# Two transformer layers on one core: the router's weights stand in the first stage, zeros are written in four parts, and three stage starts are split up

## The edit

In the first stage the router's weights are the standing operand and 512 tokens go past them; the logits, which come out as 8 lines, are copied out by ScalarE and transposed back by TensorE, one pipeline step later. Only the zeros of the first batch are written in the first stage; those of batches 1 to 3 are issued by SyncE at steps 0, 8 and 16 of the attention, and a send waits for its own batch's zeros alone. In `experts_l1` the first expert's weights are loaded, rounded and split in three parts with a semaphore each. In the scans only the halo of the shift buffer `u` is cleared, the state is cleared after the first split, and small preparations move between ScalarE, VectorE and GpSimd.

```diff
+def zero_batch(sp, buf0, zeros, batch, zeroed):
+    whole = ROWS0 // BATCH // ZERO_ROWS
+    for e in range(E0):
+        at = e * ROWS0 + batch * (ROWS0 // BATCH)
+        rows = lambda a, n: buf0[at + a * ZERO_ROWS:at + (a + n) * ZERO_ROWS, :].rearrange("(p r) d -> p (r d)", r=ZERO_ROWS)
+        sp.dma_start(rows(0, 112), zeros[0:112, :]).then_inc(zeroed[batch], 16)
+        sp.dma_start(rows(112, whole - 112), zeros[0:whole - 112, :]).then_inc(zeroed[batch], 16)
...
 def normalise_l0(...)
+        pF = [ps(f"pF{i}", [8, TILES, P]) for i in range(2)]
+        lines = [spare_room[...][0:8, at:at + R]... for at in (ZERO_ROWS * SENT, ZERO_ROWS * SENT + R)]
...
-                for n in range(rows0 // share):
-                    sp.dma_start(buf0[n * share:(n + 1) * share, :].rearrange("(p r) d -> p (r d)", r=ZERO_ROWS), zeros[0:part, :]).then_inc(zeroed, 16)
+                zero_batch(sp, buf0, zeros, 0, zeroed)
...
-                unrolled(6, ITEMS, (0, measure), (1, centre), (3, keep), (4, find_best), (5, find_which))
+                unrolled(7, ITEMS, (0, measure), (1, centre), (4, keep), (5, find_best), (6, find_which))
...
+                def keep_lines(it):
+                    act.wait_ge(lined.sem, lined.at(it.g))
                     act.wait_ge(routed.sem, routed.at(it.g - 2))
-                    nc.scalar.activation(xt[it.s][:], pT[it.s][:], ACT.Copy).then_inc(kept.sem, 1)
+                    nc.scalar.activation(lines[it.s][:], pF[it.s][:], ACT.Copy).then_inc(lines_kept.sem, 1)
...
                 def route_rows(it):
                     pe.wait_ge(kept.sem, kept.at(it.g))
+                    pe.wait_ge(lines_kept.sem, lines_kept.at(it.g - 2))
+                    for k in range(KD):
+                        i = t_.matmul(pF[it.s][:].rearrange("e t p -> e (t p)"), rw[:, k, :], xt[it.s][:, k, :], start=(k == 0), stop=(k == KD - 1))
+                    i.then_inc(lined.sem, 1)
+
+                def turn_back(it):
+                    pe.wait_ge(lines_kept.sem, lines_kept.at(it.g))
                     pe.wait_ge(logit.sem, logit.at(it.g - 2))
                     for n in range(TILES):
-                        for k in range(KD):
-                            i = t_.matmul(pL[it.s][:, n, :], xt[it.s][:, k, n * P:(n + 1) * P], rw[:, k, :], start=(k == 0), stop=(k == KD - 1))
+                        i = t_.transpose(pL[it.s][:, n, :], lines[it.s][:, n, :], env.ident[0:8, 0:8])
                     i.then_inc(routed.sem, 1)
...
-                unrolled(4, ITEMS, (1, turn), (2, route_rows))
+                unrolled(4, ITEMS, (1, turn), (2, route_rows), (3, turn_back))
...
 def attend_l0(...)
+                def empty_batch(it):
+                    if it.g % 8 == 0 and it.g < 24:
+                        zero_batch(sp, buf0, zeros, it.g // 8 + 1, zeroed)
+
-                unrolled(DEPTH, ITEMS, (9, store), (4, empty))
+                unrolled(DEPTH, ITEMS, (0, empty_batch), (9, store), (4, empty))
...
                 def send(it):
-                    if it.g == 0:
-                        pool.wait_ge(zeroed, 16 * (E0 * ROWS0 // (96 * ZERO_ROWS)))
+                    if it.g % (ITEMS // BATCH) == 0:
+                        pool.wait_ge(zeroed[it.g // (ITEMS // BATCH)], 16 * 2 * E0)
...
 def experts_l1(...)
                 def weights_high(it):
+                    if first(it):
+                        for n in range(3):
+                            dve.wait_ge(first_loaded[n], 16)
+                            v.tensor_copy(w[0][0][:, n], raw[0][:, n]).then_inc(first_high, 1)
...
                 def split(it):
+                    if first(it):
+                        for n in range(3):
+                            pool.wait_ge(first_high, n + 1)
+                            p.tensor_tensor(w[1][0][:, n], raw[0][:, n], w[0][0][:, n].bitcast(F32), ALU.subtract).then_inc(first_low, 1)
...
                 def up_products(it):
-                    pe.wait_ge(w_low.sem, w_low.at(it.g))
+                    if not first(it):
+                        pe.wait_ge(w_low.sem, w_low.at(it.g))
...
+                            if first(it) and f == 0:
+                                pe.wait_ge(first_low, n_w + 1)
...
 def mixer(...)
-                p.memset(state[:], 0.0).then_inc(made, 1)
-                p.memset(u[:], 0.0).then_inc(made, 1)
-                pool.wait_ge(made, 7)
+                p.memset(u[:, :, :, 0:HALO] if backward else u[:, :, :, P:W], 0.0).then_inc(made, 1)
                 for n, c in enumerate(COLUMNS):
+                    if n == 1:
+                        p.memset(state[:], 0.0).then_inc(made, 1)
                     pool.wait_ge(w_high, n + 1)
                     p.tensor_tensor(w[1][:, :, c], w_raw[:, :, c], w[0][:, :, c].bitcast(F32), ALU.subtract).then_inc(w_low, 1)
+                pool.wait_ge(made, 7)
...
-                        for place, to in zip(DT_BANKS, (grow, fade, whole)):
+                        for place, to in zip(DT_BANKS, (fade, grow)):
                             a.activation(to[:].rearrange("p t h -> p (t h)"), bank[place][:, 0:NT * NH], ACT.Exp).then_inc(dt_act, 1)
+                        for b in range(BATCH):
+                            i = a.activation(whole2[side(b), b // 2].rearrange("p t h -> p (t h)"),
+                                             bank[DT_BANKS[2]][side(b), b * TB * NH:(b + 1) * TB * NH], ACT.Exp)
```

More of the change, by code:

```diff
@@ L258, in join_on_tensor, with normalise_l0 @@
         i.then_inc(self.product, 1)
-def normalise_l0(nc, env, x, xn, mv, std1, logits, best, which, buf0, rows0, zeros, zeroed, router_w, rb_rows, first, attn_w, cols0, bo_rows):
+def normalise_l0(nc, env, x, xn, mv, std1, logits, best, which, buf0, rows0, zeros, zeroed, router_w, rb_rows, first, attn_w, cols0, bo_rows, spare_room):
     TILES = 4
@@ L277, in normalise_l0 @@
         pT = [ps(f"pT{i}", [P, KD, R]) for i in range(2)]
-        pL = [ps(f"pL{i}", [P, TILES, 8]) for i in range(2)]
+        pL = [ps(f"pL{i}", [P, TILES, 8]) for i in range(2)]; pF = [ps(f"pF{i}", [8, TILES, P]) for i in range(2)]
+        lines = [spare_room[:].rearrange("p a h t -> p (a h t)")[0:8, at:at + R].rearrange("e (t p) -> e t p", t=TILES)
+                 for at in (ZERO_ROWS * SENT, ZERO_ROWS * SENT + R)]
         x_loaded = [sem(f"x_loaded{i}") for i in range(ITEMS)]
@@ L285, in normalise_l0 @@
         turned, kept = Steps(sem("turned"), 1), Steps(sem("kept"), 1)
+        lined, lines_kept = Steps(sem("lined"), 1), Steps(sem("lines_kept"), 1)
         routed, logit, bests = Steps(sem("routed"), 1), Steps(sem("logit"), 1), Steps(sem("bests"), 1)
@@ L301, in _ @@
                 sp.wait_ge(zeros_set, 1)
-                part = 96
-                share = part * ZERO_ROWS
-                for n in range(rows0 // share):
-                    sp.dma_start(buf0[n * share:(n + 1) * share, :].rearrange("(p r) d -> p (r d)", r=ZERO_ROWS), zeros[0:part, :]).then_inc(zeroed, 16)
+                zero_batch(sp, buf0, zeros, 0, zeroed)
                 sp.wait_ge(weights_loaded, 48)
@@ L377, in keep_turned @@
                     act.wait_ge(turned.sem, turned.at(it.g))
+                    act.wait_ge(lined.sem, lined.at(it.g - 2))
+                    nc.scalar.activation(xt[it.s][:], pT[it.s][:], ACT.Copy).then_inc(kept.sem, 1)
+                def keep_lines(it):
+                    act.wait_ge(lined.sem, lined.at(it.g))
                     act.wait_ge(routed.sem, routed.at(it.g - 2))
-                    nc.scalar.activation(xt[it.s][:], pT[it.s][:], ACT.Copy).then_inc(kept.sem, 1)
-                kept.open(act)
-                unrolled(4, ITEMS, (2, keep_turned))
+                    nc.scalar.activation(lines[it.s][:], pF[it.s][:], ACT.Copy).then_inc(lines_kept.sem, 1)
+                for stage in (kept, lines_kept):
+                    stage.open(act)
+                unrolled(4, ITEMS, (2, keep_turned), (3, keep_lines))
             @block.tensor
@@ L399, in route_rows @@
                     pe.wait_ge(kept.sem, kept.at(it.g))
+                    pe.wait_ge(lines_kept.sem, lines_kept.at(it.g - 2))
[4 more added lines that the diff above has]
+                    pe.wait_ge(lines_kept.sem, lines_kept.at(it.g))
                     pe.wait_ge(logit.sem, logit.at(it.g - 2))
                     for n in range(TILES):
-                        for k in range(KD):
-                            i = t_.matmul(pL[it.s][:, n, :], xt[it.s][:, k, n * P:(n + 1) * P], rw[:, k, :], start=(k == 0), stop=(k == KD - 1))
+                        i = t_.transpose(pL[it.s][:, n, :], lines[it.s][:, n, :], env.ident[0:8, 0:8])
                     i.then_inc(routed.sem, 1)
-                for stage in (turned, routed):
+                for stage in (turned, lined, routed):
                     stage.open(pe)
-                unrolled(4, ITEMS, (1, turn), (2, route_rows))
+                unrolled(4, ITEMS, (1, turn), (2, route_rows), (3, turn_back))
```

(82 more changed lines are left out.)

## The computation

```python
x = L0_attn_x                       # 8192 tokens of 256
xn = _layernorm(x, axis=-1)
x = x + _L0_attn_ref(xn, ...) + _L0_ffn_ref(xn, ...)    # phase attention; 8 experts, best 2 of each token, capacity 614
xn = _layernorm(x, axis=-1)
x = x + _L1_attn_ref(xn, ...) + _L1_ffn_ref(xn, ...)    # scan forward and backward; 32 experts, best 1, capacity 320

# in _L0_ffn_ref
logits = jnp.einsum('btc,ce->bte', x, router_w) + router_b        # 256 -> 8
buf = jnp.zeros((E, expert_capacity, Cc), x.dtype)
expert_inputs = buf.at[ei.ravel(), pos.ravel()].add(xr)           # rows sent to their expert
# in _L1_ffn_ref
g = jnp.einsum('ech,ehf->ecf', buf, w_gate)
u = jnp.einsum('ech,ehf->ecf', buf, w_up)
y = jnp.einsum('ecf,efh->ech', jax.nn.silu(g) * u, w_down)
```

## Baseline

| | us |
|---|---|
| median of 3 runs | 3922.25 (3922.17 to 3926.52) |
| profiled execution's own time | 3917.47 |
| its span | 3915.8 |
| TensorE busy | 3604.8 (92%) |
| VectorE busy | 2434.0 (62%) |
| ScalarE busy | 1883.1 (48%) |
| GpSimd busy | 2224.8 (57%) |

### Its profile

How to read it: one execution, slowest core, us unless ns; L and a number is a source line. 1 busy time by engine, 2 the same in 40 slices (tenths; PEclk the granted TensorE clock), 3 DMA queues, 4 the chain that set the end, 5 groups by cost and what they waited for, 6 DMA issues and landing times. The chain is left out here.

```text
span 3915.8 us, 68396 instructions
## 1 busy us (share of the span) xinstructions
PE 3604.8 (92%) x20846; PEld 2970.9 (76%) x20848; DVE 2434.0 (62%) x4784; ACT 1883.1 (48%) x3420; POOL 2224.8 (57%) x1638
## 2 busy tenths in 40 slices
PE   8699979999999999999684999999979889999998
PEld 8466668888888888888453777777779767777776
DVE  6488844344443444443586777777755567777776
ACT  1478733333333333333345666666633465555554
POOL 2588837666666766665313555555558745554554
PEclk9899989999999999999656999999999989999999
DMA  9133332222222222221471111111146511111111
GB/s 313 50 97 110 100 94 53 51 45 52 55 54 43 54 50 43 64 32 26 124 238 53 56 54 56 60 55 59 40 151 210 160 45 55 54 55 59 56 49 38
DMA packets 299344, 304.92 MB, mean 78 GB/s; under 512 B 108584, under 2 KB 250090, under 8 KB 298980
## 3 DMA queue, kind: packets, MB, share of 16 engines
q1 hardware_dynamic: 177684, 244.16, 20.3%
q0 software_dynamic: 119808, 54.68, 7.6%
q10 hardware_dynamic: 1616, 3.15, 0.3%
HBM read 163.33 MB, written 137.89 MB: 77 GB/s over the span
## 5 line engine op out<-in xcount | busy, mean ns | idle before, releaser
L1203 POOL TENSOR_TENSOR m_ht_lo<-m_act,m_ht_hi 128x492 fp32r<-128x492 f32 x320 | 431.8, 1349 | 319.9 <-DVE m_ht_hi L1143 319.9
L1149 DVE SCALAR_TENSOR_TENSOR m_prod<-m_pH,m_cols,m_gate 128x492 f32<-128x492 f32 x320 | 233.5, 730 | 532.7 <-ACT m_gate L1252 416.2
L1218 POOL DMA_INDIRECT dram_res<-mf_decay_all,m_to_row x160 | 385.6, 2410 | 133.9 <-issue 82.4
L1252 ACT ACTIVATE m_gate<-m_pG,m_gate_bias 128x492 f32<-128x492 f32 x320 | 215.0, 672 | 484.2 <-PE m_pG L1323 480.7
L1342 PE MATMUL m_pO<-m_w_hi,m_ht_hi 128*123 128x256 f32 x1280 | 361.7, 283 | 1.5 <-issue 1.3
L1342 PE MATMUL m_pO<-m_w_lo,m_ht_hi 128*123 128x256 f32 x1280 | 359.4, 281 | 0.0
L1342 PE MATMUL m_pO<-m_w_hi,m_ht_lo 128*123 128x256 f32 x1280 | 359.0, 280 | 0.0
L2026 POOL TENSOR_TENSOR mb_seg_hi<-mb_da_hi,mb_upto 128x1024 fp32r<-128x1024 f32 x64 | 121.0, 1890 | 344.5 <-DVE mb_yz L2155 335.4
L2026 POOL TENSOR_TENSOR mf_seg_hi<-mf_da_hi,mf_upto 128x1024 fp32r<-128x1024 f32 x64 | 121.0, 1890 | 327.3 <-DVE mf_yz L2155 320.6
L1323 PE MATMUL m_pH<-m_xt_hi,m_w_hi 128*128 128x492 f32 x640 | 249.2, 389 | 6.7 <-issue 6.7
L1323 PE MATMUL m_pG<-m_xt_hi,m_w_hi 128*128 128x492 f32 x640 | 248.9, 389 | 0.0
(11 more groups left out here) (485 smaller groups left out, 11037.5 us busy)
## 6 DMA issues: line engine op xcount, KB each, us to landing
m_raw<-in_w_experts SPq DMA_DIRECT2D x32, 768.0 KB, 5.2
dram_buf<-mf_decay_all SPq DMA_DIRECT2D x41, 487.5 KB, 9.4
m_x_in<-dram_buf SPq DMA_DIRECT2D x40, 455.0 KB
dram_xt<-c_xt SPq DMA_DIRECT2D x32, 512.0 KB, 3.1
mf_xt<-dram_xt SPq DMA_DIRECT2D x64, 256.0 KB
mb_xt<-dram_xt SPq DMA_DIRECT2D x64, 256.0 KB, 2.6
dram_buf<-mf_decay_all SPq DMA_DIRECT2D x32, 320.0 KB
n_x_in<-in_x SPq DMA_DIRECT2D x16, 512.0 KB, 8.2
```

Source lines behind the costliest of these rows:

```text
L1149: v.scalar_tensor_tensor(out=prod[hc % 2][:], in0=pH[hc % 2][:], scalar=cols[:, 0, bass.ds(e, 1), hc:hc + 1].rearrange("p o c -> p (o c)") ...
L1203: p.tensor_tensor(ht[1][:, hc, :], act_f[hc % 2][:], ht[0][:, hc, :].bitcast(F32), ALU.subtract).then_inc(h_low.sem, 1)
L1218: pool.indirect_dma_start(res0[:, :], bass.IndirectOffsetOnAxis(ap=to_row[0:GP, it.lane % HELD, t:t + 1], axis=0), scaled_out[it.s][0:GP, ...
L1252: a.activation(gate[hc % 2][:], pG[hc % 2][:], ACT.Identity, bias=gate_bias[u][:, hc:hc + 1]).then_inc(gated.sem, 1)
```

## Forecast, written ahead of the run

TensorE paced the first stage at 5.01 us per group; VectorE would pace after the change. First stage 15 us plus starts 7 minus zeros 1 gave 21 us faster: 3901 us, range 3890 to 3912.

## On the chip

| | before | after |
|---|---|---|
| median of 6 runs, us | 3922.21 (3916.10 to 3926.52) | 3900.54 (3893.89 to 3900.98) |
| profiled execution's own time, us | 3917.47 | 3899.02 |
| its span, us | 3915.8 | 3897.2 |
| TensorE busy, us | 3604.8 | 3578.3 |

What follows compares the result with a forecast made beforehand.

Steps and rivals of the forecast that it cites:

- TensorE's time for a group: First stage: with the router's weights standing, TensorE needs some 3.5 us per group of four tiles, against a 5.01 us period.
- the way back: First stage, router: returning the logits costs TensorE an estimated 0.5 us per group.
- two matmuls of 512 columns cost about 1.03 us: First-stage router: two matmuls of 512 columns cost about the same as four full-precision ones of 256 columns, 1.03 us.
- the transposes keep their 1.95: First stage: unstated assumption that a group's transposes still take TensorE 1.95 us after the change.
- The pace and the stage's end: First stage: VectorE then paces at 4.33 us per group, and the end comes 8 + 7 = 15 us earlier.
- The last normalisation: First stage, VectorE: after twelve steady groups it ends about 8 us earlier than 83.40 us.
- The tail behind it: From last normalisation to the first stage's end: a single chain from transposes to index, about 7 us.
- a second holder of the stage's end: First stage: SyncE's zeros, issued until 89.28 us, no longer hold it; a quarter takes 15.4 us, over near 43 us.
- Zeros beside the attention: Attention: zeros issued there delay a store now and then, counted as 1 us lost.
- The rival: Attention: in-order SyncE puts 46 us of zeros before the stores, attention waits it all out, 3947 us; slower given 0.04.
- The other starts: Scan starts and first expert's split by thirds: 7 us gained in all, as not all lies on the path.
- 3.3 us of clearing in each scan: Scan start: clearing shift buffer and state ahead of GpSimd's first split costs about 3.3 us; most of it goes.

## Looking back

### Why the prediction was right in its total and wrong in steps

**The main cause.** In the traces of the two kernels 14.9 of the 18.6 us between them come from the first stage, and there from TensorE leaving the lower of its two clock levels (1.2 GHz, against 2.4), once SyncE's zeros no longer hold the stage's end as well. What shows the clock: with two wide matmuls that nobody reads added to every group of the old first stage, the kernel took 3921.6 us against 3926.2 of the kernel before (ratio 0.9985 [0.9974, 0.9996]). More work, less time: the eight transposes of a group fell from 1.95 to 1.07 us, and the narrow matmuls from 3.42 to 1.95. What shows that both halves are needed: the router's new form alone took 3923.9 against 3926.2 us (no difference resolved), as SyncE went on issuing zeros until 92.1 us with VectorE done at 81.7; the zeros in four parts alone left the stage's end where it was (3922.6 against 3926.2 us, and where these 3.6 us lie is open); the two together took 3909.4 us against 3924.0, 14.5 us less.

Of this clock the Trainium skill, in "TensorE: Matmul & The Clock Gate", Part 1 (The HAM clock gate), says: "the default state is throttled, and activity releases the throttle". This case's trace agrees in that added wide matmuls took the transposes from 1.95 to 1.07 us; before, TensorE had been busy for 20.00 of 20.00 us at the lower level.

**TensorE's time for a group: 3.5 us forecast, 3.38 measured, by two errors that cancel.** The forecast took 1.95 us for the transposes, 1.03 for two matmuls of 512 columns and 0.5 for the way back, a figure that no row carried. The trace has 1.09, 1.88 and 0.41. The 1.03 came from a row of four 256-column records that was read as four matmuls. But each of these full-precision matmuls leaves two records in the trace: two matmuls of 512 columns stand as four, and the sixteen narrow ones of the forecast are eight, as the loop over four tiles and two halves of the 256 features has it. At the lower level the two wide ones take 3.58 us, as the first group shows, no less than the eight narrow ones did with 3.42. With the transposes' 1.95 us that would be 5.53 us, an estimate from these rows, against 5.01 of the old group: fewer instructions alone would have saved nothing. The step that failed is "two matmuls of 512 columns cost about 1.03 us", and beside it the silent one that the transposes keep their 1.95. That the sum came out is luck.

**The pace and the stage's end: right, with offsetting sizes.** VectorE paces, as forecast, with 4.24 us for a group where 4.33 were forecast. The last normalisation ends 11.2 us earlier (72.25 instead of 83.40) where 8 were forecast: besides the faster pace, three of the first groups followed each other after 3.35 to 3.70 us, where 5.01 was the rule before. The tail behind it takes 10.1 us instead of the 7 forecast. The end comes 14.9 us earlier where 15 were forecast. That SyncE's zeros were a second holder of the stage's end was forecast and is shown: without moving them 5 of these 15 us remain.

**Zeros beside the attention: 1 us forecast, none seen.** The attention, from its first transpose to its last add, took 376.4 us before and 375.9 after; over eight kernels it took 375.9 to 378.3 with zeros beside it and 376.4 to 378.5 without. The rival, in which all 46 us of issues hold up the stores, had the order of SyncE right and overlooked the slack. SyncE's queue in the attention, kernel after:

```profile
256.24 0.36 SPq L488 DMA_DIRECT2D dram_res<-a_res  x1
...
257.17 0.58 SPq L133 DMA_DIRECT2D dram_buf<-mf_decay_all  x1
...
279.26 1.97 SPq L134 DMA_DIRECT2D dram_buf<-mf_decay_all  x1
281.34 1.51 SPq L488 DMA_DIRECT2D dram_res<-a_res  x1
...
284.10 0.99 SPq L488 DMA_DIRECT2D dram_res<-a_res  x1
...
288.18 0.36 SPq L488 DMA_DIRECT2D dram_res<-a_res  x1
...
298.84 0.36 SPq L488 DMA_DIRECT2D dram_res<-a_res  x1
```

A store due near 266.9 us, by the rhythm of 10.66 us, came at 281.34, some 14 us late; the next came at 284.10, some 6.5 us late, and the third was back in rhythm at 288.18. As the attention grew no longer, the result buffers held that much. The first two of the three batches were out before the first store, at 192.68.

**The other starts: 7 us forecast, 12.4 measured alone (7.8 to 17.7), and for another reason.** The forecast counted 3.3 us of clearing in each scan ahead of GpSimd's first split. That is off the path: after the change the split starts 1.2 us into the scan instead of 4.3, and the first product still comes at 7.2 us instead of 6.2, released by ScalarE's queue. In the traces of the two kernels the scans' first outputs come 6.4 and 3.0 us sooner after their starts, and the second experts' first product 1.3 us sooner after the forward scan's last output, of up to 3.7 forecast: GpSimd's split released it before, VectorE's low part of the rows (`m_xt_lo`) does after.

What the traces offer in the clearing's place is ScalarE. VectorE in the forward scan of the kernel before:

```profile
2109.41 7.11 DVE L2206 COPY mf_whole<-mf_whole 64x128 f32<-64x128 f32 x4
2116.55 2.34 DVE L2112 SCALAR_TENSOR_TENSOR mf_bank<-mf_u,mf_conv,mf_bank 128x512 f32<-128x512 f32 x3
2123.90 2.34 DVE L2112 SCALAR_TENSOR_TENSOR mf_bank<-mf_u,mf_conv,mf_bank 128x512 f32<-128x512 f32 x3 [5.01 <-ACT mf_bank L2252]
```

ScalarE in the same stretch, ahead of what VectorE waits for:

```profile
2119.42 1.76 ACT L2331 ACTIVATE mf_skip_c<-mf_rows 64x1 f32<-64x1 f32 x8
2121.22 1.28 ACT L2334 ACTIVATE mf_skip_d<-ident,mf_skip_c 128x128 f32<-128x128 f32 x4
```

And VectorE at the same place after the change, which makes `skip_c` at the scan's start and `skip_d` on GpSimd:

```profile
2103.11 2.34 DVE L2187 SCALAR_TENSOR_TENSOR mf_bank<-mf_u,mf_conv,mf_bank 128x512 f32<-128x512 f32 x3 [2.04 <-ACT mf_bank L2325]
```

In all twelve scans of the six kernels with the old start VectorE waits here 5.01 to 5.03 us, and 2.04 us in all four scans of the two kernels with the new one: 3.0 us less in each scan, about what the two preparations took together (1.76 + 1.28).

A second difference shows in some scans only, the four small copies on VectorE (7.11 us in the rows above). GpSimd beside them in the kernel before:

```profile
2108.87 2.38 POOL L2026 TENSOR_TENSOR mf_seg_lo<-mf_da_lo,mf_upto 128x1024 fp32r<-128x1024 f32 x1
...
2112.67 1.91 POOL L2026 TENSOR_TENSOR mf_seg_hi<-mf_da_hi,mf_upto 128x1024 fp32r<-128x1024 f32 x1
2114.52 1.90 POOL L2026 TENSOR_TENSOR mf_seg_lo<-mf_da_lo,mf_upto 128x1024 fp32r<-128x1024 f32 x1
```

The copies took 7.11 us together while GpSimd worked, and 0.97 us in the backward scan of the same execution. The view by tile has the shortest, the median and the longest of the forward four in ns:

```profile
L2206 DVE COPY mf_whole<-mf_whole x4: 219/1071/4655, 2109.4 to 2111.9; 64x128 f32<-64x128 f32 x4
```

After the change ScalarE writes the same data with its exponentials:

```profile
2096.00 1.11 ACT L2399 ACTIVATE mf_whole<-mf_bank 64x128 f32<-64x128 f32 x4
```

The Trainium skill, in "SBUF — State Buffer", section "SBUF: two separate sides", describes the port pair that VectorE and GpSimd share as an exclusive lock held for a whole instruction. The trace agrees with that in the copies' spread, from 0.22 to 4.66 us for the same size. The copies cannot be the whole of the gain: they took about 7.1 us in four of the twelve scans with the old start, 2.7 in one and about 1 us in seven. With the long ones a scan's first output came after 79.2 to 81.4 us, with the others after 75.9 to 78.5, and with the new start after 71.4 to 74.3. In the means over these kernels the new start gives some 5.5 us in the forward scan, 4.6 in the backward one and 1.6 in the second experts, together some 12 us, near the 12.4 measured. Neither ScalarE's preparations nor the copies were moved alone, so how the 12.4 us divide among them is not shown.

**The sum.** 15 + 7 - 1 = 21 us were forecast and 21.7 were measured. That the total came so close is in part luck, as its terms were missed both ways. The first stage and the starts, each changed alone, give 14.5 + 12.4 = 26.9 us; with the ratio's interval the whole lies between 14.5 and 25.1 us, and each part's own interval is some 8 to 10 us wide, so no conflict between them is shown, and no exact share of either.

### What to carry to other kernels

Before pricing matmuls from rows, compare one unchanged kind (here the transposes) in several stages: if it takes nearly twice as long in one of them, TensorE is at the other clock level there, and a price read at one level does not hold at the other. Look for the second holder of a stage's end before moving the first: here the router's new form alone and the moved zeros alone each left the time nearly where it was. Count the records that one matmul leaves in the trace before taking its price from an "x4". And look for a suspect of one trace in the others: the long copies stood in four of twelve scans, the wait of 5.0 us for ScalarE in all twelve.

### What the runs showed of the hardware that was not expected

TensorE was busy for all 20.00 us of a 20-us window with transposes and narrow matmuls behind weight loads, and stayed at the lower level throughout. With one wide matmul of 512 columns added per group the clock swung (granted clock 0.67 and 0.66 over two windows) and the kernel took 3934.3 against 3926.2 us, in one run; with two the rows are those of the upper level and the kernel took 3921.6. So a little more of the same useless work turned a loss into a gain.

The granted clock in the profile reads 1.00 from the span's start until its first recorded change, whatever the level: eight transposes took 1.95 us at a reading of 1.00, 1.94 us at 0.51 and 1.09 us at 1.00. And writing zeros at 305 GB/s (DMA share 0.97) beside TensorE cost these matmuls nothing: without the zeros eight transposes and eight narrow matmuls again took 1.95 and 3.42 us.
